# Placing the edges of a graph layer: owners and low digits read back from memory instead of transposed and spread on TensorE

## The chip, the cores and the metric

The kernel runs on one NeuronCore of a Trainium2 chip (trn2). The metric is the device time of one execution in microseconds. The kernel before was timed three times: median 11335.25 us, from 11312.04 to 11346.74.

## The reference

A graph layer over N = 6250 nodes of 256 values and E = 200000 edges (`src`, `dst`, five attributes each). Cut to what matters:

```python
K = typed_linear(x, Wk, bk, node_type)      # Q, V alike: one matrix per node type
row, col = (edge_index[0], edge_index[1])
att, v = edge_msgs(K[row], Q[col], V[row], e1, e2)
att_i, v_i = edge_msgs(K[col], Q[row], V[col], e2, e1)
att = seg_softmax(att, col, n)
att_i = seg_softmax(att_i, row, n)
agg = jax.ops.segment_sum(res, col, num_segments=n) + jax.ops.segment_sum(res_i, row, num_segments=n)
```

Then a typed linear over `agg`, a residual and two layer norms. `e0` to `e2` are cosines of the logarithm of the edges' times. The sums over edges run in both directions, so the kernel sorts the edges by their owner (a tile of 128 nodes) twice, once by source and once by destination.

## The kernel before

The program is a chain of stages, each with its own streams for the five engines: grouping and projecting the nodes (0 to 316 us of the profile), counting the edges of each owner (`count_owners`, to about 719), placing the edges' records by scatters (`place_edges`, to about 3786), the exchange, which gathers node rows and computes the messages in 208 steps (to about 7640), and the sums and the output behind it. The change touches the second, the third and the start of the fourth.

Edges lie in 1568 columns of 128 (one edge per partition). `place_edges` goes through them in **groups** of 16 columns, 98 groups, and each group in four **units** u = 0 to 3: the direction is u % 2, and u // 2 is the half (8 columns). For every column and direction it needs the place of each edge within its owner: how many edges of the owner lay in earlier columns of the same lane of eight, and how many edges of the same node tile stand at lower partitions of this column. In unit order:

- ACT copies the owners of a group to `own_g` and its digits to `piece_g` (L678, L679) and fills the records (L702 to L705).
- PE transposes `piece_g` once a group (L719), DVE spreads it into a block form `rows` (L784), and PE's `spread` (L732, two matmuls a unit into `pB`) brings the other edges' owners to all partitions. DVE compares them with the partition's own owner, times a triangle, and sums: `scalar_tensor_tensor` L810, eight a unit, 32 a group, result `below`. It reads `pB` from PSUM.
- DVE builds the one-hots of the next group's digits (L426, L427, in unit 1); PE transposes eight of them a unit (L725, into `pT`) and ACT copies them to `t_lo` (L683).
- PE's `look_up` multiplies `t_lo` with the running counters `cur` (L742, 16 matmuls into `pL`), DVE picks and sums (L820 `prod`, L824 `found`), and PE adds this unit's counts to `pC` (L747, eight matmuls). ACT (L687 `whole`, L689) and DVE (L788) turn `pC` into the next `cur`, in two parts.
- After unit 3 DVE makes slots and addresses (L828 to L834), and POOL issues 16 indirect scatters of records (L845), one a column. Everything of group g + 1 may run beside the scatters of group g; two sets of buffers take turns.

Each engine's order is as written in its stream; semaphores join them (`s_tps` transposes done, `s_tlo` one-hots in SBUF, `s_l` look-up done, `s_cnt` counts done, `s_addr` addresses done). SP's queue in this stage loads the projected node table into `far_tab` (L650, L653, for the exchange), clears a tail of 102 columns of `bys` (L662), and clears two columns for each of 49 owners, one after the other (L670).

At the end of the counting, POOL has built two masks for the stage behind it (`sel` and `block4`), and PE waits for DVE's comparison before the sums of each direction (L599). In the exchange, SP loads records (L921), PE works the angles and gathers rows of `tab` by one-hot matmuls (L1079, L1093), POOL gathers rows from DRAM (L953), and DVE's first result is L1143.

## Time and profile before

| what | before |
| --- | --- |
| median of three runs | 11335.25 us (11312.04 to 11346.74) |
| the profiled execution | 11352.0 us |
| its span | 11349.8 us |
| PE / DVE / POOL / ACT busy | 56% / 58% / 50% / 40% of the span |
| mean granted clock of TensorE | 0.663 of full speed |
| POOL's scatters L845 | 1568, 1570.2 us busy, mean 1001 ns |
| DVE's comparisons L810 | 3136, 880.0 us busy, mean 347 ns |

The busy shares are of the whole span and mix stages that have different limits; the rows below are read by stage. The profile comes from one execution, whose own time stands beside its span: work and waits are summed against that one. A name such as L810 is the line of the kernel's file. In the rows a bracket shows how long the engine was idle before an instruction and what ended it: an instruction of another engine, `issue` (nothing that the profile shows), or `remote` (a semaphore whose sender isn't matched).

### The profile page before, as it was taken

Reading aid. Unit: us, or ns where it says so; the run is one execution under the profiler, and the core shown is the slowest. Engines: PE = TensorE matmul, PEld = TensorE weight load, DVE = VectorE, ACT = ScalarE, POOL = GpSimd, SP = SyncE. Lnnn points to the kernel's source line nnn. Section 1 sums busy time; section 2 is a strip of 40 time slices with the busy share of each in tenths; the row PEclk is TensorE's granted clock in tenths of the full one; section 3 lists DMA queues with packets and bytes.
Section 4 is the critical chain, followed back from the end, with each engine's and each line's share of the span. In section 5 each row is a group of like instructions: output and inputs, shape, how many; then the busy total and the mean of one; then the engine's idle time right before and its main releaser. Section 6 shows DMA issues by size and latency. Waiting matters only on the chain. (4 is left out here: it accounts for less than half of the span.)

```text
span 11349.8 us, 129574 instructions
## 1 busy us (share of the span) xinstructions
PE 6303.6 (56%) x30472; PEld 3921.3 (35%) x30473; DVE 6529.7 (58%) x13975; ACT 4492.2 (40%) x13471; POOL 5624.2 (50%) x5544
## 2 busy tenths in 40 slices
PE   4875555555555565666655666560211158839964
PEld 2753333333333222222222322220111136637753
DVE  2876666666666455555555655553000048868875
ACT  0012222222222345554544554441000048839963
POOL 6315555555555555655555655556777730003325
PEclk7555555555555677777777777775555579969987
DMA  4131000000000476767666776676766699749872
GB/s 144 47 102 36 2 2 2 2 2 2 2 2 2 135 225 217 233 217 223 220 214 215 231 227 222 219 205 207 239 213 214 210 190 246 235 140 281 280 240 86
DMA packets 1375397, 1740.28 MB, mean 153 GB/s; under 512 B 411297, under 2 KB 1178255, under 8 KB 1374831
## 3 DMA queue, kind: packets, MB, share of 16 engines
q1 hardware_dynamic: 872610, 822.00, 23.5%
q0 software_dynamic: 255392, 657.61, 19.3%
q10 hardware_dynamic: 247216, 259.01, 7.6%
q14 instruction: 156, 1.28, 0.0%
q8 instruction: 23, 0.38, 0.0%
HBM read 1092.78 MB, written 683.17 MB: 156 GB/s over the span
## 5 line engine op out<-in xcount | busy, mean ns | idle before, releaser
L845 POOL DMA_INDIRECT recs<-place_rec,place_addr x1568 | 1570.2, 1001 | 1802.4 <-DVE place_rec L834 1307.5
L1541 PE MATMUL sum_pS<-sum_row,sum_oh 128*128 128x260 f32 x6656 | 1701.0, 410 | 1179.6 <-issue 833.2
L1093 PE MATMUL exch_pG<-far_tab,exch_ohT 128*128 x3328 | 1775.3, 690 | 589.6 <-issue 441.7
L953 POOL DMA_INDIRECT exch_row<-table,exch_of x1664 | 1594.1, 958 | 727.9 <-issue 559.7
L1541 PEld LDWEIGHTS sum_pS<-sum_row,sum_oh 128*128 128x128 f32 x6656 | 1286.6, 200 | 1593.6 <-issue 937.3
L1093 PEld LDWEIGHTS exch_pG<-far_tab,exch_ohT 128*128 128x128 f32 x3328 | 766.2, 244 | 1609.5 <-issue 1609.5
L1161 POOL DMA_INDIRECT bys<-sum_pb x920 | 963.2, 1047 | 315.4 <-issue 298.3
L1161 POOL DMA_INDIRECT bys<-exch_pb x624 | 625.1, 1002 | 948.9 <-DVE exch_pb L1150 756.8
L1589 DVE TENSOR_TENSOR edge_acc<-edge_acc,sum_pS 128x260 f32 x832 | 352.2, 423 | 1274.8 <-DMA soft_key<-keys 880.1
L1504 POOL TENSOR_TENSOR sum_row<-sum_row,agg_al 128x448 f32<-128x448 f32 x208 | 282.1, 1357 | 1485.2 <-DMA sum_row<-bys 1485.2
L1557 ACT ACTIVATE sum_off<-kept_ramp,sum_neg 128x128 f32<-128x128 f32 x3328 | 1014.5, 387 | 0.0
L1563 ACT ACTIVATE sum_oh<-sum_off 128x1024 f32<-128x1024 f32 x416 | 439.7, 1057 | 1338.5 <-DMA soft_key<-keys 879.8
L1007 ACT ACTIVATE exch_pb<-exch_pG 128x192 f32<-128x192 f32 x1664 | 552.6, 332 | 1007.4 <-remote 408.6
L810 DVE SCALAR_TENSOR_TENSOR place_junk<-place_pB,place_own_g,sort_tri 128x128 bf16<-128x128 f32 x3136 | 880.0, 347 | 18.9 <-issue 16.0
L732 PE MATMUL place_pB<-place_rows,sort_sel 64*128 64x512 bf16 x784 | 464.0, 593 | 581.2 <-DVE place_junk L810 440.4
L1079 PE MATMUL exch_pX<-far_blk,kept_below 64*128 64x384 f32 x416 | 260.6, 717 | 919.1 <-issue 510.5
L683 ACT ACTIVATE place_t_lo<-place_pT 128x1024 f16<-128x1024 bf16 x392 | 398.0, 1015 | 711.5 <-remote 526.4
L687 ACT ACTIVATE place_whole<-place_pC 128x392 f32<-128x392 f32 x394 | 194.2, 493 | 1093.6 <-remote 1069.3
L725 PE MATMUL place_pT<-kept_ident_b,sort_oh_lo 128*128 128x128 bf16 x3136 | 433.7, 312 | 347.5 <-ACT place_t_lo L683 203.9
L1008 ACT ACTIVATE exch_kc<-exch_pG 128x248 f32<-128x248 f32 x1664 | 626.2, 376 | 0.0
L742 PE MATMUL place_pL<-place_cur,place_t_lo 128*128 128x49 f16 x6272 | 416.4, 219 | 352.9 <-issue 345.3
L1118 DVE TENSOR_TENSOR exch_oh<-exch_lob,kept_ramp 128x1024 bf16<-128x1024 bf16 x208 | 143.2, 688 | 742.4 <-ACT exch_lob L979 320.7
(288 smaller groups left out, 11825.0 us busy)
## 6 DMA issues: line engine op xcount, KB each, us to landing
spill<-exch_row SPq DMA_DIRECT2D x208, 1024.0 KB
sum_row<-bys SPq DMA_DIRECT2D x208, 1024.0 KB, 5.1
sum_row<-spill ACTq DMA_DIRECT2D x206, 1024.0 KB
mid<-exch_pb SPq DMA_DIRECT2D x208, 660.0 KB
sum_pb<-mid SPq DMA_DIRECT2D x184, 660.0 KB
exch_row<-table,exch_of POOLq DMA_INDIRECT x1664
recs<-place_rec,place_addr POOLq DMA_INDIRECT x1568
bys<-sum_pb POOLq DMA_INDIRECT x920
```

The source lines that it names most:

```text
L725: last = nc.tensor.transpose(pT[:, t, :], oh_lo[:, par, u % 2, :, u // 2 * LN + t], k.ident_b[:])
L732: nc.tensor.matmul(pB[b][:], sel[:, u % 2 * 4 + u // 2 * 2 + b, :], rows[:, par], start=True, stop=True).then_inc(s_b[b], 1)
L810: last = nc.vector.scalar_tensor_tensor(out=junk[:, b, t, :], in0=pB[b][:, t, :], scalar=own_g[:, par, d, c:c + 1], in1=tri[:], op0=ALU.is ...
L845: nc.gpsimd.indirect_dma_start(recs, bass.IndirectOffsetOnAxis(addr[:, par, 0, t:t + 1], 0), rec[:, par, t, :], None).then_inc(s_scat[par] ...
L953: nc.gpsimd.indirect_dma_start(row[q][:, t, TD:TD + S.TW], None, table, bass.IndirectOffsetOnAxis(of[q][:, t:t + 1], 0)).then_inc(s_row[q] ...
L1007: nc.scalar.activation(pb[q][:, t, 0:PROJ], pG[t % 3][:, 0:PROJ], ACT.Copy)
L1008: nc.scalar.activation(kc[h][:, t, 0:DK + PROJ], pG[t % 3][:, PROJ:GW], ACT.Copy).then_inc(s_ev, 1)
L1093: nc.tensor.matmul(pG[t % 3][:, 0:GW], ohT[ring(j, 2)][:, t, :], flat[:, bass.ds(tiles[t] * GW, GW)], start=True, stop=True).then_inc(s_ga ...
L1161: return nc.gpsimd.indirect_dma_start(bys, bass.IndirectOffsetOnAxis(pb[:, t, S.SLOTC:S.SLOTC + 1].bitcast(I32), 0), pb[:, t, :], None, bo ...
L1541: last = nc.tensor.matmul(pS[j % SETS * HG + t // 2][:, 0:AW], oh[h][:, t, :], row[j][:, t, :], start=(t % 2 == 0), stop=(t % 2 == 1))
L1557: last = nc.scalar.activation(off[:, t, :], k.ramp[:], ACT.Abs, bias=neg[h][:, t:t + 1])
L1563: nc.scalar.activation(oh[h][:], off[:], ACT.Relu, bias=1.0, scale=-1.0).then_inc(s_oh, 1)
```

## The change

Counting: behind the two sums of a direction, PE transposes the owners (`own`, f32) and the low digits (`piece`, bf16) of that direction in four batches, ACT copies each batch to SBUF as int16 and bf16, and SP stores them to two new tensors in DRAM, `owners` and `lows`, one row of 128 edges a column. The masks `sel` and `block4` and POOL's 82 instructions for them go; one column of partition numbers (`pid`, then `minus`) comes.

Placing: SP reads each group's rows back to all 128 partitions at once, four transfers of 512 KB a group (`near` and `near_lo`, each direction), two groups ahead and as soon as DVE and ACT have finished with the buffer. `spread`, `owner_rows` and the transposes go from PE, L784 goes from DVE. The comparison (now L781 to L785) reads `near` (int16) and `tri_b` (bf16), both in SBUF, in one run of eight. ACT makes `t_lo` from `near_lo` in two steps, absolute distance to the partition's number and then 1 minus it, cut at zero (L714, L716), in the place of the one copy L683. The 49 clears are spread over the loop's turns, one a turn, with the loads.

Exchange: the node table is loaded here (`exch_tab`, L921 and L924), behind the first four record loads, and PE waits for it before its first angles.

```diff
@@ -495,14 +503,27 @@
...
+            full = CT // P
+            for d in range(2):
+                sp.wait_ge(s_turned, len(batches) // 2 * (d + 1))
+                for to, of in ((owners, whole), (lows, part)):
+                    sp.dma_start(to[d, 0:full * P, :].rearrange("(b c) e -> c b e", c=P), of[:, d, 0:full, :]).then_inc(s_kept, 16)
+                    if full < NK:
+                        sp.dma_start(to[d, full * P:CT, :], of[0:CT - full * P, d, full, :]).then_inc(s_kept, 16)
...
+            sp.wait_ge(s_kept, 64 * (1 + (full < NK)))
...
             nc.scalar.activation(ln[:], ea[:, :, 0:3], ACT.Ln, bias=1.0)
+            for n, (d, bs) in enumerate(batches):
+                act.wait_ge(s_turn, n + 1)
+                w = min(P, CT - bs[0] * P)
+                nc.scalar.activation(whole[0:w, d, bs[0]:bs[0] + len(bs), :], pW[0:w, 0:len(bs), :], ACT.Copy)
+                nc.scalar.activation(part[0:w, d, bs[0]:bs[0] + len(bs), :], pV[0:w, 0:len(bs), :], ACT.Copy).then_inc(s_turned, 1)
...
-            link(nc.gpsimd.memset(sel[:], 0.0))
-            for q in range(8):
-                for off in (0, 16):
-                    for t in range(4):
-                        link(nc.gpsimd.affine_select(out=sel[:, q, :], in_=sel[:, q, :], compare_op=ALU.not_equal, fill=1.0,
-                                                     base=-(q // 4 * 32 + off + q % 4 * 4 + t), pattern=[[0, P]], channel_multiplier=1))
-            link(nc.gpsimd.memset(block4[:], 0.0))
-            for r in range(0, 64, 4):
-                link(nc.gpsimd.affine_select(out=block4[:], in_=block4[:], compare_op=ALU.not_equal, fill=1.0,
-                                             base=-r, pattern=[[-1, 4], [0, P]], channel_multiplier=1))
+            link(nc.gpsimd.iota(pid[:], pattern=[[0, 1]], base=0, channel_multiplier=1))
...
+                pe.wait_ge(s_piece, 1)
+                for n, (of, bs) in enumerate(batches):
+                    if of == d:
+                        pe.wait_ge(s_turned, n)
+                        for j, b in enumerate(bs):
+                            w = min(P, CT - b * P)
+                            nc.tensor.transpose(pW[0:w, j, :], own[:, d, b * P:b * P + w], k.ident[:])
+                            last = nc.tensor.transpose(pV[0:w, j, :], piece[:, d, 0, b * P:b * P + w], k.ident_b[:])
+                        last.then_inc(s_turn, 1)
...
@@ -600,7 +623,7 @@
...
-        piece_g = s.sb("piece_g", [P, 2, P], BF16)
...
-        rows = s.sb("rows", [64, 2, 4, P], BF16)
+        near = s.sb("near", [P, 2, 2, SG, P], I16)
+        near_lo = s.sb("near_lo", [P, 2, 2, SG, P], BF16)
+        away = s.sb("away", [P, LN, P], F16)
+        tri_b = s.sb("tri_b", [P, P], BF16)
         t_lo = s.sb("t_lo", [P, 2, LN, P], F16)
         whole = s.sb("whole", [P, 2, LO])
         cur = s.sb("cur", [P, 2, 2, LO], F16)
-        junk = s.sb("junk", [P, 2, 4, P], BF16)
+        junk = s.sb("junk", [P, 2, LN, P], BF16)
...
         @block.sync
         def _(sp):
+            def load(g, par):
+                for d in range(2):
+                    sp.dma_start(near[:, par, d], bc(owners[d, bass.ds(g * SG, SG), :], 0, P)).then_inc(s_near[par], 16)
+                    sp.dma_start(near_lo[:, par, d], bc(lows[d, bass.ds(g * SG, SG), :], 0, P)).then_inc(s_nlo[par], 16)
+
...
+                sp.wait_ge(s_clear, 16 * (o + 1))
+                sp.dma_start(rows_of[:, bass.ds(at[0], 2), :], bc(none[:], 1, 2)).then_inc(s_clear, 16)
...
-            for a, b, c in ((0, S.PROJ, 0), (S.KW, S.TW, S.PROJ)):
-                if NO > 1:
-                    sp.dma_start(e.tab[:, 0:NO - 1, c:c + b - a],
-                                 table[0:(NO - 1) * P, a:b].rearrange("(o p) f -> p o f", p=P)).then_inc(s_tab, 16)
-                sp.wait_ge(s_edge, 1)
-                sp.dma_start(e.tab[0:S.LAST, NO - 1, c:c + b - a], table[(NO - 1) * P:S.N, a:b]).then_inc(s_tab, 16)
+            load(0, 0)
+            load(1, 1)
+            sp.wait_ge(s_none, 2)
+            sp.dma_start(rows_of[:, NT - S.FREE:NT, :], bc(none[:], 1, S.FREE)).then_inc(s_clear, 16)
...
-                _, at = nc.values_load_multi_w_load_instructions(
-                    tails[0:1, o:o + n], engines=[nc.sync.engine], min_val=0, max_val=NT - 2,
-                    skip_runtime_bounds_check_because="an owner's last tiles")
-                for i, c in enumerate(at):
-                    sp.wait_ge(s_clear, 16 * (o + i + 1))
-                    sp.dma_start(rows_of[:, bass.ds(c, 2), :], bc(none[:], 1, 2)).then_inc(s_clear, 16)
+            with sp.Fori(0, NG // 2 - 1) as i:
+                for par in range(2):
+                    sp.wait_ge(s_eq, U * (2 * i + par + 1))
+                    sp.wait_ge(s_tlo, U * (2 * i + par + 1))
+                    load(2 * i + par + 2, par)
+                clear(i)
+            for o in range(NG // 2 - 1, NO):
+                clear(o)
             sp.wait_ge(s_clear, 16 * (NO + 1))
-            sp.wait_ge(s_tab, 16 * 2 * (1 + (NO > 1)))
             sp.wait_ge(s_ang, 16 * 4 * S.G)
...
             def stage(g, par):
-                nc.scalar.activation(own_g[:, par], own[:, :, bass.ds(g * SG, SG)], ACT.Copy)
-                nc.scalar.activation(piece_g[:, par, 0:4 * SG].rearrange("p (d a t) -> p d a t", d=2, a=2), piece[:, :, :, bass.ds(g * SG, SG)], ACT.Copy).then_inc(s_stage, 1)
-
-            def transposed(n, u):
-                act.wait_ge(s_tps, n + 1)
-                nc.scalar.activation(t_lo[:, u % 2], pT[:], ACT.Copy).then_inc(s_tlo, 1)
+                nc.scalar.activation(own_g[:, par], own[:, :, bass.ds(g * SG, SG)], ACT.Copy).then_inc(s_stage, 1)
+
+            def low_one_hots(n, u, par, turn):
+                c = u // 2 * LN
+                act.wait_ge(s_nlo[par], 32 * (turn + 1))
+                if not isinstance(n, int) or n >= 2:
+                    act.wait_ge(s_l, n - 1)
+                nc.scalar.activation(away[:], near_lo[:, par, u % 2, c:c + LN, :], ACT.Abs, bias=minus[:]).then_inc(s_away, 1)
+                act.wait_ge(s_away, n + 1)
+                nc.scalar.activation(t_lo[:, u % 2], away[:], ACT.Relu, bias=1.0, scale=-1.0).then_inc(s_tlo, 1)
...
         @block.tensor
         def _(pe):
-            def owner_rows(g, par):
-                pe.wait_ge(s_stage, g + 1)
-                pe.wait_ge(s_rows, g)
-                nc.tensor.transpose(pR[:, 0, :], piece_g[:, par, :], k.ident_b[:]).then_inc(s_rowp, 1)
-
-            def transposes(g, par, u):
-                pe.wait_ge(s_oh, g + 1)
-                pe.wait_ge(s_tlo, U * g + u)
-                for t in range(LN):
-                    last = nc.tensor.transpose(pT[:, t, :], oh_lo[:, par, u % 2, :, u // 2 * LN + t], k.ident_b[:])
-                last.then_inc(s_tps, 1)
-
-            def spread(g, par, u):
-                pe.wait_ge(s_rows, g + 1)
-                for b in range(2):
-                    pe.wait_ge(s_eq[b], U * g + u)
-                    nc.tensor.matmul(pB[b][:], sel[:, u % 2 * 4 + u // 2 * 2 + b, :], rows[:, par],
-                                     start=True, stop=True).then_inc(s_b[b], 1)
...
@@ -742,6 +756,7 @@
...
                 last.then_inc(s_l, 1)
+                pe.wait_ge(s_oh, g + 1)
                 for t in range(LN):
...
             def body(g, par, i, more):
                 for u in range(U):
-                    if u < U - 1:
-                        transposes(g, par, u + 1)
-                    elif more:
-                        transposes(g + 1, 1 - par, 0)
-                    if u == 2 and more:
-                        owner_rows(g + 1, 1 - par)
                     look_up(g, par, u)
-                    if u < U - 1:
-                        spread(g, par, u + 1)
-                    elif more:
-                        spread(g + 1, 1 - par, 0)
             in_turns(pe, NG, body)
...
 
             def body(g, par, i, more):
                 link, n_link = chain(dve, s_link, g * PER)
+                dve.wait_ge(s_stage, g + 1)
+                dve.wait_ge(s_near[par], 32 * (i + 1))
                 for u in range(U):
                     d, half, n = u % 2, u // 2, U * g + u
-                    for b in range(2):
-                        dve.wait_ge(s_b[b], n + 1)
-                        for t in range(4):
-                            c = half * LN + 4 * b + t
-                            last = nc.vector.scalar_tensor_tensor(
-                                out=junk[:, b, t, :], in0=pB[b][:, t, :], scalar=own_g[:, par, d, c:c + 1], in1=tri[:],
-                                op0=ALU.is_equal, op1=ALU.mult, accum_out=below[:, par, d, c:c + 1])
-                        last.then_inc(s_eq[b], 1)
+                    for t in range(LN):
+                        c = half * LN + t
+                        last = nc.vector.scalar_tensor_tensor(
+                            out=junk[:, d, t, :], in0=near[:, par, d, c, :], scalar=own_g[:, par, d, c:c + 1], in1=tri_b[:],
+                            op0=ALU.is_equal, op1=ALU.mult, accum_out=below[:, par, d, c:c + 1])
+                    last.then_inc(s_eq, 1)
                     if u == 1 and more:
                         dve.wait_ge(s_cnt[1], 2 * g + 1)
                         one_hots(nc, S, k, oh_lo, oh_hi, piece, ramp_hi, 1 - par, (g + 1) * SG).then_inc(s_oh, 1)
-                    if u == 2 and more:
-                        owner_rows(g + 1, 1 - par)
...
@@ -880,7 +873,8 @@
...
+        blk = e.blk
+        tab = s.sb("tab", [P, NO, GW])
...
+            for a, b, c in ((0, PROJ, 0), (S.KW, S.TW, PROJ)):
+                if NO > 1:
+                    sp.dma_start(tab[:, 0:NO - 1, c:c + b - a],
+                                 table[0:(NO - 1) * P, a:b].rearrange("(o p) f -> p o f", p=P)).then_inc(s_tab, 16)
+                sp.wait_ge(s_clr, 1)
+                sp.dma_start(tab[0:S.LAST, NO - 1, c:c + b - a], table[(NO - 1) * P:N, a:b]).then_inc(s_tab, 16)
...
             transposes(0, 0, 0)
+            pe.wait_ge(s_tab, 16 * 2 * (1 + (NO > 1)))
             angles(0)
```

On PE, in the middle of the placing loop, one unit of the kernel before (`place_pL` is the look-up, `place_pC` the counts, `place_pT` the transposes, `place_pB` the spreading):

```order
L742 MATMUL place_pL<-place_cur,place_t_lo 128x49 x16
L747 MATMUL place_pC<-sort_oh_hi,sort_oh_lo 128x49 x8
L732 MATMUL place_pB<-place_rows,sort_sel 128x512 x2
L723 REGISTER_ALU
L725 MATMUL place_pT<-kept_ident_b,sort_oh_lo 128x128 x8
L717 REGISTER_ALU
L719 MATMUL place_pR<-kept_ident_b,place_piece_g 128x128
```

and of the changed kernel, two units:

```order
L756 MATMUL place_pL<-place_cur,place_t_lo 128x49 x16
L759 REGISTER_ALU
L762 MATMUL place_pC<-sort_oh_hi,sort_oh_lo 128x49 x8
L751 REGISTER_ALU
L756 MATMUL place_pL<-place_cur,place_t_lo 128x49 x16
L762 MATMUL place_pC<-sort_oh_hi,sort_oh_lo 128x49 x8
```

A unit of PE has 34 matmuls before (35 with L719) and 24 now.

On ACT in the same loop, the kernel before (`place_whole` and `place_cur` are the counters):

```order
L682 REGISTER_ALU
L683 ACTIVATE place_t_lo<-place_pT 128x1024
L687 ACTIVATE place_whole<-place_pC 128x392
L688 REGISTER_ALU
L689 ACTIVATE place_cur<-place_whole 128x392
```

and the changed one (`place_away` is the absolute distance):

```order
L714 ACTIVATE place_away<-place_near_lo,sort_minus 128x1024
L715 REGISTER_ALU
L716 ACTIVATE place_t_lo<-place_away 128x1024
L720 ACTIVATE place_whole<-place_pC 128x392
L721 REGISTER_ALU
L722 ACTIVATE place_cur<-place_whole 128x392
```

Each unit has one 1024-element ACT instruction more, and what it reads comes from SP's transfers, no longer from PE.

## Rows read from the trace of the kernel before

**Rows 1.** Windows: us, busy time and count of each engine, PEclk, DMA share, GB/s

```profile
719.00:752.00 33.00, 22.36 (x184) 14.60 (x184) 28.43 (x110) 13.15 (x32) 0.49 (x1) 0.50 1.02 322
1000.00:3700.00 2700.00, 1407.92 (x12000) 916.26 (x11999) 1825.81 (x7616) 759.01 (x1579) 1401.05 (x1398) 0.50 0.02 2
3786.00:3842.00 56.00, 36.28 (x96) 17.58 (x96) 20.19 (x26) 27.87 (x92) 28.95 (x31) 0.67 0.59 172
```

**Rows 2.** Timeline, POOL, one group: start, us, engine, line, out<-in, idle before

```profile
1500.39 0.96 POOL L845 DMA_INDIRECT recs<-place_rec,place_addr  x1 [10.33 <-DVE place_rec L834]
...
1506.70 1.16 POOL L845 DMA_INDIRECT recs<-place_rec,place_addr  x1 [0.30 <-issue]
1508.16 1.31 POOL L845 DMA_INDIRECT recs<-place_rec,place_addr  x1 [0.30 <-issue]
...
1519.87 0.95 POOL L845 DMA_INDIRECT recs<-place_rec,place_addr  x1 [0.31 <-issue]
1531.46 0.96 POOL L845 DMA_INDIRECT recs<-place_rec,place_addr  x1 [10.63 <-DVE place_rec L834]
```

**Rows 3.** Timeline, PE, the same group

```profile
1503.35 0.87 PE L742 MATMUL place_pL<-place_cur,place_t_lo 128*128 128x49 f16 x16
1504.05 0.94 PE L747 MATMUL place_pC<-sort_oh_hi,sort_oh_lo 128*128 128x49 bf16 x8
...
1506.48 1.07 PE L725 MATMUL place_pT<-kept_ident_b,sort_oh_lo 128*128 128x128 bf16 x8
```

**Rows 4.** Timeline, ACT, the same group

```profile
1514.59 0.50 ACT L687 ACTIVATE place_whole<-place_pC 128x392 f32<-128x392 f32 x1 [9.97 <-remote]
...
1521.68 1.02 ACT L683 ACTIVATE place_t_lo<-place_pT 128x1024 f16<-128x1024 bf16 x1 [6.03 <-remote]
1523.35 0.50 ACT L687 ACTIVATE place_whole<-place_pC 128x392 f32<-128x392 f32 x1 [0.64 <-remote]
```

**Rows 5.** Timeline, DVE, the same group

```profile
1505.81 1.22 DVE L426 TENSOR_TENSOR sort_oh_lo<-sort_piece,kept_ramp 128x2048 bf16<-128x2048 bf16 x1
...
1510.33 0.85 DVE L820 TENSOR_TENSOR place_prod<-place_pL,sort_oh_hi 128x392 f32<-128x392 f32 x1 [1.22 <-remote]
...
1523.09 0.42 DVE L784 TENSOR_TENSOR place_rows<-place_pR,sort_block 64x512 bf16<-64x512 bf16 x1 [4.68 <-remote]
...
1524.80 0.56 DVE L788 SCALAR_TENSOR_TENSOR place_cur<-place_pC,place_cur 128x392 f16<-128x392 f32 x1
```

**Rows 6.** Waits of ACT, 1000 to 3700 us: total, times, longest

```profile
ACT place_whole L687 <- remote: 963.3, 146, 11.2
```

**Rows 7.** Timeline, POOL, the first two groups' first scatters

```profile
751.51 0.98 POOL L845 DMA_INDIRECT recs<-place_rec,place_addr  x1 [349.36 <-DVE place_rec L834]
...
787.84 0.96 POOL L845 DMA_INDIRECT recs<-place_rec,place_addr  x1 [15.69 <-DVE place_rec L834]
```

**Rows 8.** Groups of one line and shape: busy us, mean ns, idle before

```profile
L810 DVE SCALAR_TENSOR_TENSOR place_junk<-place_pB,place_own_g,sort_tri 128x128 bf16<-128x128 f32 x3136 | 880.0, 347 | 18.9 <-issue 16.0
...
L683 ACT ACTIVATE place_t_lo<-place_pT 128x1024 f16<-128x1024 bf16 x392 | 398.0, 1015 | 711.5 <-remote 526.4
...
L1563 ACT ACTIVATE sum_oh<-sum_off 128x1024 f32<-128x1024 f32 x416 | 439.7, 1057 | 1338.5 <-DMA soft_key<-keys 879.8
```

**Rows 9.** Timeline, DVE, the output stage: the same operation on two SBUF inputs

```profile
11099.73 0.48 DVE L1827 SCALAR_TENSOR_TENSOR out_v<-out_u,out_inv,out_row 128x256 f32<-128x256 f32 x1
```

**Rows 10.** Timeline, PE in the projection, then in the counting's tail

```profile
277.65 1.04 PE L364 MATMUL proj_pT<-kept_ident,proj_xr 128*128 128x128 f32 x8
...
695.50 5.70 PE L599 MATMUL count_pO<-count_ge,kept_ones 49*1 49x416 f32 x8 [5.07 <-DVE count_ge L569]
```

**Rows 11.** Timeline, the start of the exchange, SP and DVE

```profile
3786.24 1.78 SPq L921 DMA_DIRECT2D exch_rec<-recs  x4
...
3824.24 0.35 DVE L1143 COPY exch_pQ<-exch_row 128x192 f32<-128x192 f32 x1
```

**Rows 12.** DMA issues, 719 to 752 us: count and KB each

```profile
far_tab<-table SPq DMA_DIRECT2D x1, 5952.0 KB
far_tab<-table SPq DMA_DIRECT2D x1, 4608.0 KB
```

77 lines of the change are left out of this document (38 added, 39 removed).

## The prediction

> **What bounds the kernel now.** I read the stages first, in the windows. In the placing stage no engine is full: from 1000 to 3700 us DVE is busy 1826 of 2700 us, PE 1408, POOL 1401, ACT 759, and DMA's share is 0.02 [rows 1]. So a chain bounds it, and I followed one group. POOL's first scatter starts at 1500.39, the last of the 16 at 1519.87, the next group's first at 1531.46 [rows 2]: a period of 31.1 us, of which 19.5 are the scatters and 11.6 the rest. 16 scatters a group in all 98 make the 1568 of the profile.
>
> What PE reports arrives late while the scatters run. PE starts the counts of unit 1 at 1504.05 and is through in 0.94, but ACT, which waits for nothing else, reads them at 1514.59, after 9.97 us of "remote" [rows 3, 4]. The look-up of the same unit is through at about 1504.2 and DVE uses it at 1510.33 [rows 3, 5]. The transposes that PE started at 1506.48 reach ACT at 1521.68, after 6.03 us [rows 3, 4]. At 1523.09 and 1523.35 everything left comes at once: DVE's L784 and ACT's counters of unit 2 [rows 4, 5]. That is 22.7 to 23.0 us behind the burst's start, some 3 behind its last scatter. These waits are the largest of the stage: 963 us on one line of ACT [rows 6]. I call 1523.3 the **flush**. From it to the next burst are 8.1 to 8.4 us of DVE work, almost without a gap (prod, found, low parts, eight comparisons, prod, found, low parts, slots). The period is thus 22.9 us of stall plus a tail of 8.2.
>
> How fast are signals let through? From 1503.35, where PE starts the look-up, 24 matmuls have arrived by 1514.59: 0.47 us each. Up to the flush at 1523.3 PE has issued 57 (16 and 8, 8 transposes, L719, 16 and 8): 0.35 each if they came at a pace rather than in a flush.
>
> **The change, part by part.**
>
> *PE.* 41 of 137 matmuls a group go (32 transposes, 8 spreads and L719), 96 stay. PE isn't full, so their time is worth nothing by itself. What counts is that 48 signalling matmuls instead of 57 stand between the look-up of unit 1 and the counts of unit 2, on which the tail hangs.
>
> *DVE.* L784 goes: 0.42 us [rows 5], directly in the tail, and the low parts behind it move up by about 0.35. The comparison is priced by two rows: L810 takes 347 ns for 128 elements, with one input in PSUM [rows 8], L1827 takes 0.48 us for 256 with both in SBUF [rows 9]. The difference, 0.13 us, is 128 elements, so the fixed part is the same and I take no change.
>
> *ACT.* Two instructions of 1024 elements a unit, about 1.02 and 1.06 us, take the place of one of 1.015 [rows 8]. ACT goes from 759 us of 2700 to some 1200, about 14 us of each period. They don't wait for PE's arrival any more except for the buffer, and hide in the stall.
>
> *SP and DMA.* Four transfers of 0.52 MB a group. The stage moves 2 GB/s now [rows 1]; 2.1 MB at the 322 GB/s that the loads of the table reached [rows 1] is 6.5 us of each 31. They are issued a group ahead, behind DVE's and ACT's last use. One clear is queued behind two groups' loads, and nothing waits for it before the stage ends. I take nothing, with the bound below in a rival.
>
> *The period.* Forecast: the counts of unit 2 arrive at a pace of 0.40, near the middle of 0.35 and 0.47, 48 x 0.40 = 19.2 behind 2.95 us, at 22.15 instead of 22.9. That is 0.75, and with the 0.35 of L784 1.1 us a group. 96 periods give **-106 us**. At 0.35 each the gain is 2.4, at which DVE's own work begins to bound; if the flush comes nearly when it does now, it is 0.4. These are the ends of the range per period.
>
> *Counting.* A batch has 8 transposes, the f32 ones at 1.04 us for eight [rows 10], about as much in bf16 [rows 3], so some 1.1 us, and two ACT copies of 512 elements at 0.6 each (between 0.50 for 392 and 1.06 for 1024 [rows 4, 8]): 2.3 us. Four batches one after the other (the last is short) are about 8 us. PE waited 5.07 us there for DVE's comparison [rows 10], so about 3 show, in each direction: **+6 us**. POOL's 82 mask instructions lay beside DVE's loop and give nothing back.
>
> *Start of the placing.* The first loads, 2.1 MB at 322 GB/s, are 6.5 us, where the first transposes were: **+3 us**, between 0 and 6. The clear of 13 MB still runs against the first group.
>
> *Start of the exchange.* The table's 10.56 MB [rows 12] now load when SP's records are issued at 3786.24 [rows 11], and PE's first angles wait. At 322 GB/s they take 33 us alone. POOL's gathers run beside them, at 172 GB/s in all in this stretch [rows 1]; sharing makes it up to 47. DVE's first result came at 3824.24 [rows 11], 38 us in, held by the gathers too, so part of the wait was there already. I take **+28 us**, from 20 to 40. In the placing stage the load was hidden, and returns nothing: the chain of scatters is after it.
>
> **The sum.** -106 + 6 + 3 + 28 = -69 us. Against the profiled execution, 11352.0, that is 11283. It stands 17 us over the median 11335.25, so the forecast is **11266 us**. Its own range is -0.4 x 96 + 37 = -1 to -2.4 x 96 + 37 = -193, that is 11142 to 11334.
>
> **The rivals.**
>
> *The counts still wait for the flush.* If signals are held until the scatters end, whatever their number, only the 0.35 goes: -34 + 37 = +3, **11338**. For it: two arrivals at 1523.09 and 1523.35 that PE had issued at different times [rows 4, 5]. Against it: two arrivals came out in the middle of the burst, at 1510.33 and 1514.59 [rows 4, 5].
>
> *The look-up gets in first.* Without transposes and spreads ahead of it, unit 1's look-up is issued near 2.2 instead of 3.0 us. If it and its counts arrive before the stall closes, only unit 2's 24 matmuls are left in it: 24 x 0.47 = 11 from about 7, 18.5, and 8.5 of tail give 27. That is -4 x 96 + 37 = -347, **10988**.
>
> *The comparisons hold POOL* (slower). This decides the sign. While DVE runs its two one-hot instructions from 1505.81 on, with both inputs in SBUF [rows 5], two scatters take 1.16 and 1.31 us instead of 0.96 [rows 2], 0.55 more. The new comparisons also have both inputs in SBUF, where the old ones read PSUM and the scatters beside them stayed at 0.96. Sixteen of them, 4.4 us, lie in each burst. Five scatters at 0.25 to 0.3 more are 1.2 to 1.5 us by which burst and flush end later: +1.2 x 96 + 37 = +152, **11487**, less any gain of pace. It decides from 0.4 us a group on. The Trainium skill has this as a rule (SBUF — State Buffer, section "Who interferes with whom"): a VectorE instruction with two SBUF inputs contends with a GpSimd instruction that reads SBUF, one with at most one SBUF input does not. The two longer scatters agree with it, and the time that it gives is the one worked out here from their rows. Against its full price speaks that a comparison is short and leaves gaps.
>
> *The loads stretch the stall* (slower). In the first group, with DMA at 322 GB/s, the next burst came after 36.3 us, 787.84 - 751.51 [rows 1, 7]. If loads do this in each group, though they fill a fifth of it, 4.2 us a group at worst: +403 + 37, **11775**.
>
> *The change doesn't do what it says:* loads so late that each group waits for them, 6.5 us on the path, or ACT's pair in the tail. From +100 up; little speaks for it.
>
> **The chances.** Forecast 0.42; flush 0.18; look-up first 0.14; comparisons hold POOL 0.14; loads stretch 0.07; other 0.05. A measurement can tell 0.3%, 34 us, from no change. Of the forecast's range the part below 11301 is about 0.36; with the look-up's 0.14 that is faster 0.50. The rest of it, 0.06, and most of the flush case make the same 0.20; the others, and the flush case where a fixed cost is larger, slower 0.30. The range takes the look-up's case nearly and the comparisons' wholly: 11000 to 11490.
>
> **What would show it.** Right: periods near 30.0 us; ACT's counters of unit 2 before the flush; scatters at 0.96 beside the comparisons; DVE's first result of the exchange some 28 us later in its stage; the placing stage about 100 us shorter. The flush rival shows 30.7 and arrivals still at 22.9. The look-up's rival shows 27, with DVE's prod of unit 1 within 4 us of the burst's start. The comparisons' rival shows scatters over 1.1 us and bursts over 20.5. Loads that stretch show arrivals missing in every group while DMA is busy. It is wrong if periods differ from these by over 1 us, if ACT's pair stands in the tail, or if the exchange's start costs over 50 us.

## The result, and the profile after

The changed kernel takes 11169.34 us, median of eight runs (11137.58 to 11195.3), beside 11324.79 us for the kernel before in the same comparison: 0.9857 of it, 95% interval 0.984 to 0.9875. The profiled execution has a span of 11168.6 us (before 11349.8), 181.2 us less. The forecast was 69 us less.

By stage, from the two traces:

| stretch | before | after | difference | forecast |
| --- | --- | --- | --- | --- |
| counting, to the last write of DVE | 717.7 | 717.7 | 0 | +6 |
| first scatter starts at | 751.5 | 757.3 | +5.8 | +3 (and +6) |
| first period | 36.3 | 48.4 | +12.1 | 0 |
| the other 96 periods, mean | 30.91 | 28.81 | -201.4 in all | -106 |
| exchange, from its start to that of the sums | 4141.6 | 4148.2 | +6.6 | +28 |
| from there to the end | 3422.0 | 3417.7 | -4.3 | 0 |

They add up to -181.2. The exchange's stretch holds the softmax behind it too, and it alone varies by tens of us from one execution to the next (see "The node table late, alone"), so its +6.6 isn't a measured cost. First the windows of the profile after: us, busy time and count of PE, PEld, DVE, ACT and POOL, granted clock, DMA share, GB/s.

```profile
300.00:719.00 419.00, 360.97 (x3239) 318.16 (x3237) 359.14 (x464) 14.04 (x20) 11.96 (x14) 0.52 0.09 34
719.00:757.00 38.00, 10.99 (x124) 8.16 (x124) 26.57 (x101) 17.41 (x32) 0.00 (x0) 0.50 1.01 319
1000.00:3500.00 2500.00, 614.14 (x8304) 504.56 (x8304) 1778.15 (x7424) 1132.18 (x1814) 1415.26 (x1380) 0.50 0.24 79
3602.00:3658.00 56.00, 2.31 (x11) 1.66 (x12) 1.89 (x6) 2.03 (x8) 22.98 (x24) 0.50 0.91 302
```

Against [rows 1], PE does 614 us of 2500 instead of 1408 of 2700, ACT 1132 instead of 759, and DMA moves 79 GB/s instead of 2. Still no engine is full.

**A typical group** (69 of the 97 periods lie from 26.6 to 27.4 us). POOL:

```profile
2130.02 1.06 POOL L838 DMA_INDIRECT recs<-place_rec,place_addr  x1 [6.02 <-DVE place_rec L827]
...
2136.58 1.38 POOL L838 DMA_INDIRECT recs<-place_rec,place_addr  x1 [0.30 <-issue]
2138.27 1.31 POOL L838 DMA_INDIRECT recs<-place_rec,place_addr  x1 [0.30 <-issue]
...
2150.15 0.95 POOL L838 DMA_INDIRECT recs<-place_rec,place_addr  x1 [0.30 <-issue]
2157.24 1.01 POOL L838 DMA_INDIRECT recs<-place_rec,place_addr  x1 [6.14 <-DVE place_rec L827]
```

PE's look-up and counts of unit 2 in it, then ACT's counters of units 1, 2 and 3, then DVE's prod of unit 3:

```profile
2135.48 0.84 PE L756 MATMUL place_pL<-place_cur,place_t_lo 128*128 128x49 f16 x16 [1.56 <-ACT place_t_lo L716]
2136.15 0.95 PE L762 MATMUL place_pC<-sort_oh_hi,sort_oh_lo 128*128 128x49 bf16 x8
```

```profile
2137.86 0.50 ACT L720 ACTIVATE place_whole<-place_pC 128x392 f32<-128x392 f32 x1 [2.51 <-remote]
...
2143.74 0.50 ACT L720 ACTIVATE place_whole<-place_pC 128x392 f32<-128x392 f32 x1 [2.69 <-remote]
...
2153.19 0.50 ACT L720 ACTIVATE place_whole<-place_pC 128x392 f32<-128x392 f32 x1 [6.26 <-remote]
```

```profile
2153.10 0.85 DVE L813 TENSOR_TENSOR place_prod<-place_pL,sort_oh_hi 128x392 f32<-128x392 f32 x1 [5.52 <-remote]
```

PE itself is held too, and not only what it reports. The same burst ends with PE's matmuls of the next look-up one by one, about one for each scatter:

```profile
2150.14 0.20 PE L756 MATMUL place_pL<-place_cur,place_t_lo 128*128 128x49 f16 x1 [1.18 <-issue]
2151.54 0.20 PE L756 MATMUL place_pL<-place_cur,place_t_lo 128*128 128x49 f16 x1 [1.20 <-issue]
2152.94 0.20 PE L756 MATMUL place_pL<-place_cur,place_t_lo 128*128 128x49 f16 x1 [1.20 <-issue]
```

The period is 2157.24 - 2130.02 = 27.2 us. The flush still comes 23.1 us behind the burst's start, as in [rows 4, 5]. What is different stands before it: the counters of unit 1 are in after 7.8 us (14.2 before) and those of unit 2 after 13.7, where before they came with the flush. Only unit 3 is left for the flush, so one round of DVE's tail, eight comparisons with prod, found and low parts, lies inside the burst.

**Every seventh group is different**, and that was in no rival. One scatter in 112 (seven groups), always the second of a burst, starts after 2.2 us of idle instead of 0.3 in both kernels (13 times each). After the change:

```profile
1982.02 1.02 POOL L838 DMA_INDIRECT recs<-place_rec,place_addr  x1 [6.00 <-DVE place_rec L827]
1985.21 0.96 POOL L838 DMA_INDIRECT recs<-place_rec,place_addr  x1 [2.18 <-issue]
...
2004.07 0.96 POOL L838 DMA_INDIRECT recs<-place_rec,place_addr  x1 [0.30 <-DVE place_rec L827]
2005.33 1.01 POOL L838 DMA_INDIRECT recs<-place_rec,place_addr  x1 [0.31 <-issue]
...
2024.32 0.96 POOL L838 DMA_INDIRECT recs<-place_rec,place_addr  x1 [0.30 <-issue]
2048.59 1.01 POOL L838 DMA_INDIRECT recs<-place_rec,place_addr  x1 [23.31 <-DVE place_rec L827]
```

```profile
2029.24 0.50 ACT L720 ACTIVATE place_whole<-place_pC 128x392 f32<-128x392 f32 x1 [18.36 <-remote]
```

The pause lets through what waits, this group's reports come early, and the next burst follows directly: 32 scatters in a row, POOL idle 23.31 us behind them, and ACT 18.36 us without its counters. In that wait PE works, but slowly: the counts that ACT waits for come one matmul every 2 to 3 us, so they aren't reports that have lain about for 18 us.

```profile
2020.70 0.25 PE L762 MATMUL place_pC<-sort_oh_hi,sort_oh_lo 128*128 128x49 bf16 x1 [1.90 <-issue]
2023.49 0.25 PE L762 MATMUL place_pC<-sort_oh_hi,sort_oh_lo 128*128 128x49 bf16 x1 [2.55 <-issue]
2025.60 0.25 PE L762 MATMUL place_pC<-sort_oh_hi,sort_oh_lo 128*128 128x49 bf16 x1 [1.85 <-issue]
```

The two periods (23.4 and 43) are 12 us longer than two typical ones. Thirteen such pairs take back about 160 of the 366 us that 27.1 in all 96 would give.

### The profile page after: what moved, and what is told of

Read it like the earlier page. It is cut to its first block and busy times, and to the rows that moved or that the text cites. A ratio compares the mean times of both kernels' runs of the same rounds, so it can differ in the third digit from the quotient of the medians.

```text
span 11168.6 us, 122996 instructions
## 1 busy us (share of the span) xinstructions
PE 5444.7 (49%) x26506; PEld 3475.9 (31%) x26507; DVE 6496.1 (58%) x13878; ACT 4933.0 (44%) x13781; POOL 5584.3 (50%) x5463
## 5 line engine op out<-in xcount | busy, mean ns | idle before, releaser
L838 POOL DMA_INDIRECT recs<-place_rec,place_addr x1568 | 1607.3, 1025 | 1658.4 <-DVE place_rec L827 735.8
L1093 PE MATMUL exch_pG<-exch_tab,exch_ohT 128*128 x3328 | 1764.0, 686 | 585.1 <-issue 403.6
L756 PE MATMUL place_pL<-place_cur,place_t_lo 128*128 128x49 f16 x6272 | 372.7, 217 | 1974.3 <-ACT place_t_lo L716 1300.9
L1093 PEld LDWEIGHTS exch_pG<-exch_tab,exch_ohT 128*128 128x128 f32 x3328 | 758.1, 242 | 1599.9 <-issue 1599.8
L756 PEld LDWEIGHTS place_pL<-place_cur,place_t_lo 128*128 128x128 f16 x6272 | 295.2, 118 | 2068.5 <-issue 1119.5
L805 DVE SCALAR_TENSOR_TENSOR place_junk<-place_near,place_own_g,place_tri_b 128x128 bf16<-128x128 int16 x3136 | 891.2, 348 | 61.8 <-issue 39.6
L813 DVE TENSOR_TENSOR place_prod<-place_pL,sort_oh_hi 128x392 f32<-128x392 f32 x392 | 333.3, 850 | 462.6 <-remote 403.6
L1127 DVE SCALAR_TENSOR_TENSOR exch_frac<-exch_frac,exch_pX 128x384 f32<-128x384 f32 x208 | 115.2, 554 | 663.9 <-ACT exch_frac L1000 354.8
```

The costliest lines, as they stand in the source:

```text
L756: last = nc.tensor.matmul(pL[u % 2][:, t * NO:(t + 1) * NO], t_lo[:, u % 2, t, :], cur[:, d, a, t * NO:(t + 1) * NO], start=(a == 0), stop ...
L805: last = nc.vector.scalar_tensor_tensor(out=junk[:, d, t, :], in0=near[:, par, d, c, :], scalar=own_g[:, par, d, c:c + 1], in1=tri_b[:], o ...
L838: nc.gpsimd.indirect_dma_start(recs, bass.IndirectOffsetOnAxis(addr[:, par, 0, t:t + 1], 0), rec[:, par, t, :], None).then_inc(s_scat[par] ...
L1093: nc.tensor.matmul(pG[t % 3][:, 0:GW], ohT[ring(j, 2)][:, t, :], flat[:, bass.ds(tiles[t] * GW, GW)], start=True, stop=True).then_inc(s_ga ...
```

## The experiments

The experiments ran on several chips, so a kernel is compared with the kernel before on its own chip, or by its periods in the trace; periods and first-to-last times are of one execution each. "First to last" is the time from the stage's first scatter to its last: 3022.2 us before, 2832.9 after.

### Without scatters

```diff
                 for t in range(SG):
-                    nc.gpsimd.indirect_dma_start(recs, bass.IndirectOffsetOnAxis(addr[:, par, 0, t:t + 1], 0),
-                                                 rec[:, par, t, :], None).then_inc(s_scat[par], 16)
+                    pool.sem_inc(s_scat[par], 16)
```

> The kernel before without the 1568 scatters of the placing stage (their semaphore is raised by hand; the records stay padding, and bys is filled with its empty row at the stage's end, 225 MB, so only the placing stage up to its last address is to be read). Theory 1, the scatters hold what PE reports: without them no arrival is late, the period of a group falls from 31.1 us to what DVE's own work needs, 21 to 24 us, and ACT's L687 waits under 1 us of 'remote' each. Theory 2, the period is the chain of DVE, PE and ACT itself and the late arrivals only fill idle time: the period stays above 28 us.

> The changed kernel with the same omission. Theory 1: the period falls from 27.1 us to DVE's work, 20 to 22 us, and the pattern of a short and a long period every seventh group is gone; the two kernels then differ by 0.5 to 2 us a group (L784 and a hop over PE), so most of the change's gain came out of the stall. Theory 2: the gain of about 2 us a group on average is in the chain, the periods without scatters differ by 3 to 4 us as they do with them.

Both have periods of 21.0 and 21.4 us in turns, from one address write of DVE to the next, 97 of them (the first of the changed kernel 47.8). Theory 1 holds, more sharply than expected: without scatters the two kernels are equal behind the first period, so in the steady loop the gain exists only beside scatters. What L784's 0.35 us is worth with scatters isn't told apart by this. The waits of ACT for its counters from 1000 to 3300 us, the kernel before without scatters:

```profile
ACT place_whole L691 <- PE place_pC L751: 115.8, 257, 2.0
```

Before it was 963 us, longest 11.2 [rows 6].

### POOL busy with something else

```diff
                 for t in range(SG):
-                    nc.gpsimd.indirect_dma_start(recs, bass.IndirectOffsetOnAxis(addr[:, par, 0, t:t + 1], 0),
-                                                 rec[:, par, t, :], None).then_inc(s_scat[par], 16)
+                    pool.sem_inc(s_scat[par], 16)
+                    last = nc.gpsimd.memset(idle[:, t, :], 0.0)
...
```

> The changed kernel with each group's 16 scatters replaced by 16 memsets of 1024 elements on POOL, which keep it busy for about as long (0.95 us each). The records stay padding and bys is filled with its empty row at the stage's end, so only the placing stage is to be read. Theory D, the building of the scatters' descriptors and their transfers hold PE: with memsets no arrival is late and the period is 21 us, as without scatters. Rival P, a busy POOL as such (its port to SBUF) holds PE: the period stays near 27 us and units' arrivals are late.

A memset of 1024 elements takes 0.95 us on average, a scatter 1.00, and the periods are 21.0 and 21.3 us. Sixteen memsets are through in 14.35 us, though, where a burst takes 20. A POOL busy with memsets holds nothing; the indirect scatters do. A memset only writes, but POOL's reading isn't it either: in the counting of before POOL is busy with affine selects, which read SBUF, for 55.6 of the 65 us from 330 to 395, and beside them PE runs 32 matmuls in one go:

```profile
348.12 3.32 PE L589 MATMUL count_pH<-sort_oh_hi,sort_oh_lo 128*128 128x49 bf16 x32 [0.28 <-DVE sort_oh_hi L427]
```

Whether it is the making of their descriptors or their 16 x 128 small transfers isn't told apart.

### More matmuls, and either half of the change

```diff
                 pe.wait_ge(s_oh, g + 1)
+                for t in range(LN):
+                    nc.tensor.matmul(pX[:, t * NO:(t + 1) * NO], oh_lo[:, par, d, :, t], oh_hi[:, par, d, :, t],
+                                     start=True, stop=True, skip_group_check=True)
```

> The changed kernel with eight more matmuls a unit on PE, between look-up and counts, into a bank that nobody reads: 128 a group instead of 96. They cost PE 0.7 us a unit, 1 us at most on the chain in units 2 and 3. Theory (PE gets through the burst by a number of instructions): the typical period goes back from 27.1 to 30 or 31 us, as in the half change with the transposes kept, which also has 128. Rival (the hops and waits that the transposes bring, not their number): the typical period grows by at most 1.5 us, to 28.6.

Typical period 30.7 us, first to last 2980.8: most of the gain is gone, though these matmuls wait for nothing more and PE has time. The 0.7 us a unit that they take themselves is too little for 3.6 us a group. So the number of matmuls in the burst counts, as the forecast had it.

> Half the change: comparisons read the owners from SBUF as in the changed kernel, but the one-hots are transposed by PE and copied by ACT as before; no loads of the low digits. PE has 128 matmuls a group (137 before, 96 changed). Theory 1 (the number of PE's matmuls inside the burst decides): small gain, typical periods of 29.5 to 30.5 us, 11230 to 11300 us in all. Rival (the comparisons' wait for the spreading was the cost): periods near 27, most of the gain.

This half (PE's transposes and L683 put back) has periods of 31 and 27.7 us in turns for long stretches, 30.2 on average, first to last 2947.4. In time it took 0.9851 of before, interval 0.9802 to 0.99, too wide to rank it against the whole change. The trace is of the slowest of its four executions (11275.75 us, the others 11154.47 to 11242.66), so the 2947.4 may overstate what this half costs.

> The other half of the change: ACT makes the one-hots from the low digits read back, no transposes on PE, but PE still spreads the owners (8 matmuls and L719 a group) and DVE compares from PSUM. PE has 105 matmuls a group. By the number of matmuls it should lie near the changed kernel: typical periods 27 to 28 us, placing stage 2850 to 2900 us from the first to the last scatter (before 3022, changed 2833, owners alone 2947). If the spreading's place in the chain counts more than its number, periods near 30.

The other half (spreading, L719 and L784 put back) has 30.6 us typically, 30.1 on average, first to last 2949.9; 0.9968, interval 0.9951 to 0.9986. Here the count alone failed: with 105 matmuls I expected 27 to 28. It isn't DVE's comparisons that wait: all their waits from 1000 to 3500 us come to some 18 us. PE waits, with a spreading that may start only when DVE has finished with the bank, and the look-up stands behind it:

```profile
PE place_pB L775 <- DVE place_junk L847: 875.9, 390, 8.9
```

In a typical group (first scatter at 2100.73) unit 2's look-up starts 6.7 us behind the burst's start instead of 5.5, and its counts reach ACT after 22.9 us instead of 13.7. So it isn't only how many matmuls stand in the burst but also how early they are issued; which of the two tips this half isn't separated. In these traces each half gives some 75 us, both together 189, and only both together have 27 us in every typical group.

### The fills of the records moved

```diff
+                    if u == 2:
+                        act.wait_ge(s_scat[par], i * (16 * SG))
+                        nc.scalar.activation(rec[:, par, :, 0:3], ln[:, bass.ds(g * SG, SG), :], ACT.Copy)
...
```

> The changed kernel with ACT's four fills of the records (L735 to L738, which wait until the scatters of two groups ago have landed) moved behind unit 2. Every seventh group the second of two bursts back to back is followed by 43 us, and in it ACT waits 3.87 us there before it makes the next one-hots. Theory: that wait lets the stall close before the look-ups of units 1 and 2 are in; with the fills late the pair 23.4 + 43 falls to 55 to 60, 13 times, 80 to 150 us faster. Rival: PE is held from the start of the second burst whatever ACT does; within 0.3%, the pair stays near 66.

The pair stays at 23.5 and 42.8: the rival holds. PE is held from the start of the second burst, and moving ACT's 4 us frees nothing there. 0.9871, interval 0.9836 to 0.9906.

### Loads twice, the triangle in PSUM, and a slow chip

> The changed kernel with each group's 2 MB of loads made twice, the second time into tiles that nobody reads. Theory, the loads cost nothing on the path: typical period 27.1 within 0.2 us, arrivals as before. Rival, each 2 MB of loads beside the burst holds PE or POOL for 0.3 us or more: typical period 27.5 to 31 us.

> The changed kernel with the triangle in PSUM (f32), so that a comparison has one input in SBUF as before. The typical burst of 16 scatters took 19.5 to 19.8 us before and 20.0 to 20.3 in the changed kernel, and a scatter 1025 ns instead of 1001. If two SBUF inputs of DVE hold POOL: bursts back to 19.8 or less, scatters at 1001 ns, periods 0.3 to 0.5 us shorter. If the loads of near hold POOL instead: bursts stay at 20.1.

Both showed typical periods of 30.9 and 30.8 us, but on a chip where the kernel before took 11578.52 us instead of 11324.79. Their one time each, 11504.33 and 11523.63 us, is 0.6% and 0.5% under that. With the changed kernel beside them on one chip:

> The changed kernel itself, unaltered, beside the next kernels on the same chip. In the last comparison the kernel before took 11578 us instead of 11325 and two variants of the changed kernel had typical periods of 30.9 instead of 27.1, in which the counts of unit 2 came with the flush at 23 us instead of at 16. Theory, a threshold: whether these counts get through inside the burst decides between 27 and 31 us, and a slower chip or a small disturbance falls on the other side. So here the periods are 27.1 where the chip is like the first (before near 11330), and largely 31 where it is slow (before over 11500), with a gain of the whole change of 0.3 to 1%. Rival: the variants' own edits did it, and this kernel shows 27.1 on any chip.

> The loads made twice, now beside the changed kernel on the same chip. If the loads cost nothing on the path, its periods are those of the changed kernel in this comparison within 0.3 us. If they add to the stall, the typical period is 31 us where the changed kernel has 27.

> The triangle in PSUM, now beside the changed kernel on the same chip. Bursts of 19.8 to 19.9 us instead of 20.0 to 20.3 are expected again. If the comparisons' two SBUF inputs cost what the bursts show, periods are 0.2 to 0.4 us under those of the changed kernel. If the small holds of POOL let arrivals through (they are short pauses between scatters), the typical period is 31 us where the changed kernel has 27.

The changed kernel again took 0.984 (0.9809 to 0.9871), with 27.1 us typically. The kernel before took 11341.43 us here, so this is a chip like the first, and theory and rival both expected that. Twice the loads gave 27.13: the loads cost the path nothing behind the first group, whose period they made 54.6 instead of 48.8. That their 30.9 came from the slow chip is likely, as nothing else differs, but the unaltered changed kernel wasn't run there, so it isn't shown. If it is so, the change gives well under its 1.4% on such a chip.

With the triangle in PSUM bursts fell from 20.2 to 19.9 us and the mean scatter from 1026 to 1011 ns: that is the hold of POOL by two SBUF inputs, 0.3 us a burst, a quarter of what its rival had. Its periods are neither the slightly shorter ones nor the 31 that were expected: they vary from 27.1 to 30.6, median 28.3. But the pairs are gone (28.8 behind a late scatter), and first to last is 2785.6 us against 2829.3: a kernel whose typical group is slower is faster by 44 us there, as it never runs two bursts together. In the whole time it doesn't show: 11155.16 us against 11148.56 of the changed kernel's profiled execution, as its exchange took 52 us more, 4178.3 against 4126.7, with the same code.

### The node table late, alone

> The kernel before with one part of the change alone: the node table is loaded at the start of the exchange instead of the placing. In the changed kernel PE's first angles came 54 us behind the stage's start instead of 5, but the whole from there to the sums took only 6.6 us more. Theory, POOL's gathers or a later queue take most of the delay up: exchange start to sums 4 to 12 us longer, placing stage the same within 5 us, total within 0.2% of before. Rival, the 6.6 was noise around the forecast's +28: the stage is 20 to 40 us longer here.

1.0014 of before, interval 0.9991 to 1.0037, which is -10 to +43 us: no cost is seen, but the forecast's 28 us isn't excluded either. PE's first angles came 54.5 us into the stage, as in the changed kernel, where the row is

```profile
3656.98 1.64 PE L1079 MATMUL exch_pX<-far_blk,kept_below 64*128 64x384 f32 x2 [50.19 <-DMA exch_tab<-table]
```

instead of 5.2 us into it before, a delay of 49. How much of it is left at the sums isn't settled by traces. From the exchange's start to the sums the changed kernel took 4148.2 us once and 4126.7 again, and ten other kernels with the same exchange, on chips like the first, 4115.1 to 4184.8; the mean of all twelve is 4153, against 4141.6 in the only such trace of before. The trace of this run is from the slow chip and can't be set against those. So the 6.6 lies inside the scatter of one execution, and that the stage takes up most of the 49 us is likely, with nothing to 40 us left.

### Stops in the burst

If a pause lets through what is held, POOL should make some.

```diff
                 for t in range(SG):
+                    if more and t == 6:
+                        pool.wait_ge(s_cnt[1], 2 * g + 4)
+                        pool.sem_inc(s_turn, 1)
+                    if more and t == 11:
+                        pool.wait_ge(s_cnt[0], 2 * g + 5)
+                        pool.sem_inc(s_turn, 1)
```

> The changed kernel with two stops in each burst of POOL: before scatter 6 it waits until PE's counts of unit 1 of the next group have arrived, before scatter 11 for those of unit 2. Theory: the arrivals are held only while scatters follow each other without a pause, so each stop lets through all that is waiting (as the 2.2 us gap behind every 112th scatter does), costs 0.5 to 2 us, and the period falls from 27.1 to 23 to 25 us, without the pairs of 23.4 and 43: 300 to 450 us faster than the changed kernel. Rival: what is held stays held until the scatters' transfers are through as well, the stops cost more than they free; period 27 to 30, no faster.

0.9659 of before (0.9639 to 0.9678), first to last 2607.1 us. Periods from 22 to 33 behind the first, mean 26.45: the theory of the pause holds, its 23 to 25 only in a part of the groups, and against the changed kernel's 0.984 to 0.986 the gain is some 210 us where 300 to 450 were expected.

> As split_burst (two stops, periods from 23 to 29, mean 26.7), with three stops earlier in the burst: before scatter 4 for the counts of unit 1 of the next group, before 7 for unit 2, before 12 for unit 3. There unit 3's counts were still let through only at the burst's end, at 22.3 us. Theory: now no unit waits for the burst's end, mean period 22.5 to 25 us, 150 to 350 us faster than split_burst. Rival: POOL is then the bound, since it waits for units that are not yet due; mean period 26 to 28, no faster than split_burst.

The rival: bursts of 25.5 us, mean period 26.9, 0.964 (0.9596 to 0.9683), on the slow chip. POOL stands at its first stop for unit 1, and one reason is ACT: the bursts follow each other directly, ACT's fills of the records wait until the last scatters have landed (309.5 us in all from 1000 to 3300), and the one-hots of unit 1 stand behind the fills.

```profile
1972.05 0.24 ACT L735 ACTIVATE place_rec<-sort_ln 128x48 f32 x1 [4.47 <-DMA recs<-place_rec,place_addr]
```

```profile
1977.20 0.99 POOL L842 DMA_INDIRECT recs<-place_rec,place_addr  x1 [4.33 <-PE place_pC L762]
```

> The changed kernel with two stops in POOL's burst, each for one unit later than in split_burst: before scatter 6 for the counts of unit 2 of the next group, before 11 for those of unit 3; and the clear of 102 columns is made two columns a turn in the loop, so that it doesn't stand ahead of the loads of the third group. Theory: no unit is left for the burst's end, mean period 22.5 to 24.5 us; the first period falls from 48 to 25 to 37 us; 0.945 to 0.955 of before (split_burst 0.966). Rival: POOL waits too long for units not yet due, as with three stops; mean period 26 to 27.5, 0.96 to 0.97.

For the stops it is worse than the rival had it: bursts of 27.8 us, mean period 28.4, 0.9782 (0.9753 to 0.9811). But the first period fell from 48.8 to 23.8 us. Its cause stands in SP's and ACT's rows of the changed kernel:

```profile
735.61 35.20 SPq L691 DMA_DIRECT2D far_blk<-place_wb  x3
...
790.20 0.36 SPq L670 DMA_DIRECT2D place_near<-owners  x1
```

```profile
799.91 1.15 ACT L714 ACTIVATE place_away<-place_near_lo,sort_minus 128x1024 f16<-128x1024 bf16 x1 [25.48 <-DMA place_near_lo<-lows]
```

The third group's loads are issued behind small transfers (L691, L692) that stand behind a clear of 13 MB; with the clear spread over the loop the wait is gone.

> split_burst (stops before scatter 6 for unit 1 and before 11 for unit 2) with the clears spread over the loop as in stops_and_clears. There the first period fell from 48.8 to 23.8 us. Theory: the two gains add, placing stage from first to last scatter 2607 - 25 = 2580 us, 0.963 to 0.965 of before. Rival: the freed start only moves the wait to a later group; 2600 us or more.

0.9601 (0.9555 to 0.9648), first to last 2566.4: the gains add, 40.7 us where 25 were expected. The first period gives 22 of them (49.1 to 27.3); the other 19 come from a mean period of 26.25 instead of 26.45, for which no cause is shown.

```diff
...
                 for t in range(SG):
+                    for at, d, n in ((0, 0, 4), (5, 1, 4), (9, 0, 5), (13, 1, 5)):
+                        if more and t == at:
+                            pool.wait_ge(s_cnt[d], 2 * g + n)
+                            pool.sem_inc(s_turn, 1)
```

> With the spread clears and four stops: before scatter 0 for the counts of unit 0 of the next group, before 5 for unit 1, 9 for unit 2, 13 for unit 3. With three stops the bursts followed each other directly and the first unit's reports, due before the burst, were held until its first stop (due at -5.6, there at 6.9 us). Theory: the stop before the burst lets them through, every unit passes within 3 us, mean period 23 to 25 us. Rival: POOL now waits for each unit in turn, so burst and chain no longer overlap; mean period 26 us or more, no faster than split_and_clears.

**0.9572** of before (0.9541 to 0.9603), 10832.32 us beside 11328.26, the fastest of all: first to last 2506.2 us, mean period 25.65, between the 25 of the theory and the 26 of the rival. POOL's stops before scatter 5 and before scatter 0 of the next burst, then the late scatter of the seventh group, which is no stop and takes longer here:

```profile
2000.03 0.96 POOL L845 DMA_INDIRECT recs<-place_rec,place_addr  x1 [0.30 <-issue]
2002.95 0.96 POOL L845 DMA_INDIRECT recs<-place_rec,place_addr  x1 [1.97 <-PE place_pC L765]
...
2019.88 1.03 POOL L845 DMA_INDIRECT recs<-place_rec,place_addr  x1 [2.27 <-remote]
2024.15 0.96 POOL L845 DMA_INDIRECT recs<-place_rec,place_addr  x1 [3.24 <-issue]
```

ACT's counters of two units in that burst:

```profile
2006.40 0.50 ACT L723 ACTIVATE place_whole<-place_pC 128x392 f32<-128x392 f32 x1 [0.43 <-remote]
...
2012.38 0.50 ACT L723 ACTIVATE place_whole<-place_pC 128x392 f32<-128x392 f32 x1 [2.79 <-remote]
```

ACT's waits for its counters, 1000 to 3000 us (total, times, longest):

```profile
ACT place_whole L723 <- remote: 297.8, 92, 5.7
```

With the changed kernel the longest was 18.8. The intervals of the last two ratios overlap, so four stops over two is likely and not certain. The expectation's reason for the stop before the burst isn't borne out: in the group shown with three stops ACT doesn't wait for the first unit's counters, it comes to them late, behind its fills (1974.64, without a wait). The stage is still 4 us a group above its time without scatters, and in the same 2000 us the fills wait just that much a group for scatters to land:

```profile
ACT place_rec L738 <- DMA recs<-place_rec,place_addr: 321.4, 77, 5.9
```

Whether moving the fills would give the 4 us here isn't tested; in the changed kernel without stops this wait is 39.7 us in 2500, and there moving them gave nothing.

## Why the prediction was wrong

The sign and the place held: the gain is in the placing stage, in what gets through from PE during a burst, and the kernels without scatters show it. The time of 11169.34 us lies in the range, but the gain is 155 us (181 between the two profiled executions) where 69 was forecast.

**The step that failed** is the period: "the counts of unit 2 arrive at a pace of 0.40 ... at 22.15 instead of 22.9". I let every report come at one pace and took 1.1 us a group. Measured are 2.1 on average and about 4 in a typical group. The counts of unit 2 did not come a little earlier; they came at 13.7 us, well inside the burst, and took a whole round of the tail along. So the term of -106 us was -201.4. (The 0.35 also left out two spreading matmuls, 59 instead of 57, which makes it 0.34.) What spoke for the larger step, and was passed over: PE issues nothing between units now, so unit 1's reports come before much has piled up. With eight more matmuls a unit the period is 30.7 again, so a mean pace doesn't describe it. That a pile of unreported matmuls decides would fit these runs, the half with the spreading only with its later look-up; how long the pile may grow isn't measured.

**The rival "the look-up gets in first"**, to which I gave 0.14, had this step right: unit 1 is in early, look-up at 2.3 us and counters at 7.8. Its 27 us against the measured 27.1 is partly luck. It had unit 2's counts at 18.5 and a tail of 8.5 behind them; measured are unit 2's at 13.7, unit 3 held until the flush at 23.1, and a tail of 4.1. Its sign, DVE's prod of unit 1 within 4 us, failed as well: it comes after 9.1, behind the comparisons and the one-hots.

```profile
2138.67 0.56 DVE L428 TENSOR_TENSOR sort_oh_hi<-sort_piece,sort_ramp_hi 128x784 bf16<-128x784 bf16 x1
2139.14 0.85 DVE L813 TENSOR_TENSOR place_prod<-place_pL,sort_oh_hi 128x392 f32<-128x392 f32 x1
```

**That rival's time failed too**: it gave 10988 us. Its 4 us a group hold in 69 groups, but thirteen pairs take back 160 us. The profile of before had the sign of it, a late scatter and a short period (28.6 to 29.9 instead of 31.1) every seventh group, and the forecast made nothing of it.

**Start of the placing**: +3 for the first loads was +5.8. The first period's +12.1 was missed: I counted the loads' bytes and not what SP's queue holds ahead of them, a step that the forecast waved off with "I take nothing".

**Counting**: +6 was 0. PE's rows give the transposes 3.4 us a direction (the sums start at 692.14, DVE's comparison ends at 688.69), about the forecast's 3. But that POOL's mask instructions give nothing back was wrong. DVE's one-hots at the start of the loop, before and after:

```profile
L426 DVE TENSOR_TENSOR sort_oh_lo<-sort_piece,kept_ramp 128x2048 bf16<-128x2048 bf16 x31 | 42.7, 1379 | 0.1
L427 DVE TENSOR_TENSOR sort_oh_hi<-sort_piece,sort_ramp_hi 128x784 bf16<-128x784 bf16 x30 | 21.8, 727 | 0.0
```

```profile
L427 DVE TENSOR_TENSOR sort_oh_lo<-sort_piece,kept_ramp 128x2048 bf16<-128x2048 bf16 x34 | 41.5, 1221 | 2.0 <-PE count_pH L603 1.8
L428 DVE TENSOR_TENSOR sort_oh_hi<-sort_piece,sort_ramp_hi 128x784 bf16<-128x784 bf16 x34 | 19.0, 559 | 0.0
```

31 x 0.158 + 30 x 0.168 = 9.9 us were lost beside the masks. The Trainium skill (SBUF — State Buffer, section "Who interferes with whom") has this: DVE with two SBUF inputs contends with a GpSimd instruction that reads SBUF. The trace agrees: behind the masks the same one-hots of the kernel before take 1.22 us again. The forecast used the rule for the comparisons only, where it is worth 0.3 us a burst; in the counting it was worth more, on the other side.

**Start of the exchange**: +28 was +6.6 between the two traces. The delay is there (54.3 us for the 5.2), and most of it isn't seen at the sums, but neither the traces nor table_late can tell 28 from nothing, so this term is open.

**No change in the comparison's price** was right: L805 takes 348 ns, L810 took 347. The loads cost nothing beyond the first group.

## What to carry over

Before costing what an edit removes, find what the engines wait for without the suspect: one kernel without its scatters says at once that 10 of 31 us a group are at stake, and that nothing else in the edit matters to the steady loop. Where reports pile up behind a burst, a group's time has steps, not a slope: ask which unit gets in before the pile, and give that case its own large chance. And a burst is worth interrupting at the moment when a report is due; a stop for a report that isn't due yet costs as much as it frees, or more. A stage's difference between two single traces says little until the same stage has been seen in a second execution of the same kernel: the exchange differed by 21 us between two.

## What was not expected of the hardware

- While POOL issues indirect scatters of 128 rows without a pause, one each 1.26 us, PE's reports come late (10.4 us for unit 3's counts in a typical group) and then PE's matmuls come one by one, 1.4 us apart, or 2 to 3 us in a second burst back to back; ACT waited up to 18.8 us for one set of counts. 16 memsets of 0.95 us in their place do nothing of the kind. Behind a pause of 2.2 us what waited is through. The cause behind it stays open.
- One scatter in 112 starts after 2.2 us of idle instead of 0.3 (13 times in 1568, at the same places in both kernels), and after 2.8 to 5.3 us in the kernel with four stops.
- DVE's one-hots with two SBUF inputs took 1379 instead of 1221 ns beside POOL's affine selects, and two scatters a group 1.2 to 1.4 us instead of 0.96 beside the one-hots.
- Loading 4 MB a group to all partitions instead of 2 changed the typical period by less than 0.1 us.
- The same kernel took 11325 and 11579 us on two chips, 2.2% apart.
